# Third convolution of a four-layer graph network: column numbers from PSUM, turned one-hots through one bank

## The chip, the core and the metric

The kernel runs on one core of one Trainium2 chip. The metric is the device time of one execution in microseconds. The median of three runs is 2549.56 us.

A core has TensorE (PE; PEld is its weight load), VectorE (DVE), ScalarE (ACT), GpSimd (POOL) and SyncE (SP). Each has a queue of its own, and they meet at semaphores. SBUF is the memory on the chip that all of them use; TensorE writes its products into the eight banks of PSUM, and from there VectorE and ScalarE read.

## The reference

Four layers of graph network on 3125 nodes of 256 channels and 50000 edges, each a convolution over edges followed by a feed-forward block. The change is in the fourth layer's convolution, the third that sums over the edges (stage a3). It is an attention over edges with eight heads:

```python
h = jnp.einsum('nf,fhd->nhd', x, W)
a_src = jnp.sum(h * att_src, axis=-1)
a_dst = jnp.sum(h * att_dst, axis=-1)
e = jax.nn.leaky_relu(a_src[src] + a_dst[dst], NEG_SLOPE)
e_exp = jnp.exp(e - e_max[dst])
alpha = e_exp / (denom[dst] + 1e-16)
msg = h[src] * alpha[:, :, None]
out = jax.ops.segment_sum(msg, dst, num_segments=N)
```

The kernel takes a bound for each target node in place of the exact largest logit, and divides by the denominators after the sum instead of before it.

## The kernel before

Edges are sorted by target. They lie in 416 slots of 128 edges, a slot for edges of one tile of 128 target nodes. Eight slots are a group (GRP), so a stage has 52 groups, and four groups fill the ring G in the buffer BIG. Three stages sum over edges in this way: a1 and a2 for the two earlier convolutions, a3 for this one.

For a slot n of stage a3 the work is:

- GpSimd gathers 128 rows of 264 floats from the table in HBM into G, one indirect DMA per slot, with the indices from SRCI (L461). At the head of a group it waits until TensorE is done with the group that had this place of the ring.
- VectorE writes the one-hots of a group into OH4 (`onehot`, L2102): the column numbers 0 to 127, compared with the target's number within the tile (DREL). One instruction of 128x1024 for eight slots. OH4 lies in the buffer WA. The column numbers are in IOTA, in SBUF. Both other stages have them in a PSUM bank, through `columns(st)` and a matmul of `column_numbers(st)` ahead of the stage (their `onehot` is L1725).
- TensorE turns the one-hots (`turned`, L961), four into bank 4 and four into bank 5, and ScalarE copies each half into OHT, in the buffer WB (`copy_turned`, L1273).
- TensorE multiplies the turned one-hots with the targets' terms (`terms`, L970) into bank 6. With them and the gathered rows VectorE makes the logits (`logits`, L2113 to L2116), ScalarE takes their exponentials (`exps`, L1277), VectorE scales the rows by them (`scale`, L2125, one per slot).
- TensorE multiplies one-hot and scaled rows (L997) into bank k % 4, VectorE adds the bank to the accumulator ACC (L2221). A matmul waits for the add of four slots before it.

After most matmuls there is a `push` (L976): two bf16 matmuls on zeros into bank 7, whose result nobody reads.

The order is written out by hand. While a group g is summed, VectorE's queue holds, at the head, the one-hots of group g + 3; then the adds of its slots 0 and 1; at slot 2 the logits of group g + 1, which wait for the rows' landing; and from slot 4 on two scalings of group g + 1 ahead of each add. Where a tile's last slot was summed, divisions (L2161), biases (L2168), the residual (L2175) and statistics (L2182) of that tile stand at slots 0, 1 and 3 of the three groups that follow. TensorE's queue has the terms of group g + 1, a push, then the eight slots of g, and ahead of slot 4 the eight transposes of group g + 2 and a push. ScalarE has both copies of g + 2, then the exponentials of g + 1.

Of the kernel before, what the change touches and what calls it, by code (L numbers as in the profile page):

```python
# [8 lines left out]
ACT = mybir.ActivationFunctionType  # L9
# [3 lines left out]
P = 128  # L13
# [14 lines left out]
GRP = 8  # L28
NG = 4
# [98 lines left out]
def build(nc, a, out):  # L128
    ctx = ExitStack()
    with ctx:  # L130
# [5 lines left out]
        def sem(name):  # L136
            if name not in sems:
                sems[name] = ctx.enter_context(nc.semaphore(name))
            return sems[name]
# [15 lines left out]
        IDENT = sb("IDENT", [P, P])  # L155
        ONES = sb("ONES", [P, P])
        IOTA = sb("IOTA", [P, P])
# [27 lines left out]
        PB = [ctx.enter_context(nc.psum_tensor(f"PB{i}", [P, 512], F32)) for i in range(8)]  # L185
# [22 lines left out]
            return PB[(0, 1, 3, 5, 6, 7)[n // 2 % 6]] if st == "a1" else PB[(0, 1, 2, 4, 5, 6, 7)[n // 2 % 7]]  # L208

        def columns(st):  # L210
            return PB[2 if st == "a1" else 3][:, 0:P]

        def f0_bank(j):
# [51 lines left out]
        OH4, OHT = WA, WB  # L265
# [205 lines left out]
        def _(pe):  # L471
# [478 lines left out]
            def sum_attended(st):  # L950

                regs = [pe.alloc_register(f"{st}_win{k}") for k in range(GRP)]

                def turned(g, r, first):
                    pe.wait_ge(sem(f"{st}_oh"), g + 1)
                    for s in range(2):
                        if not first:
                            pe.wait_ge(sem(f"{st}_tpc"), 2 * g + s - 1)
                        for k in range(4):
                            o = (r * GRP + s * 4 + k) * P  # L960
                            mm = pe.transpose(PB[4 + s][:, k * P:(k + 1) * P], OH4[:, o:o + P], IDENT[:, :])  # L961
                        mm.then_inc(sem(f"{st}_turned"), 1)

                def terms(g, r, n0):
                    pe.wait_ge(sem(f"{st}_tpc"), 2 * g + 2)
                    pe.wait_ge(sem(f"{st}_z"), g + 1)
                    pe.load(regs, WHEAD[0:1, ds(n0, GRP)])
                    for k in range(GRP):
                        w = pe.snap(regs[k], min_val=0, max_val=(NT - 1) * 8)
                        mm = pe.matmul(PB[6][:, k * 16:k * 16 + 16].rearrange("p (a h) -> p a h", a=2), OHT[:, ((r % 2) * GRP + k) * P:((r % 2) * GRP + k + 1) * P],  # L970
                                       AD.rearrange("p (a n) -> p a n", a=2)[:, :, ds(w, 8)], start=True, stop=True)
                    mm.then_inc(sem(f"{st}_ad"), 1)

                def push():
                    for k in range(2):
                        pe.matmul(PB[7][:, 0:P], ZEROB[:, :], IDENTB[:, :], start=True, stop=True)  # L976

                pe.sem_inc(sem(f"{st}_mm"), BODY)
                turned(0, 0, True)
                pe.wait_ge(sem("g3_ad"), 1)  # L980
                turned(1, 1, False)
                terms(0, 0, 0)

                def body(i, end):
                    for q in range(NG):
                        g = i * NG + q
                        if q + 1 < end:
                            terms(g + 1, q + 1, (g + 1) * GRP)
                            push()
                        pe.wait_ge(sem(f"{st}_scaled"), g + 1)  # L990
                        for k in range(GRP):
                            if k == 4 and q + 2 < end:
                                turned(g + 2, (q + 2) % NG, False)
                                push()
                            n = i * BODY + q * GRP + k
                            pe.wait_ge(sem(f"{st}_acc"), BODY + n + 1 - 4)
                            pe.matmul(PB[k % 4][:, 0:ROW], OH4[:, (q * GRP + k) * P:(q * GRP + k + 1) * P],  # L997
                                      G[:, (q * GRP + k) * ROW:(q * GRP + k + 1) * ROW], start=True, stop=True).then_inc(sem(f"{st}_mm"), 1)
                            push()
                turns(pe, body)  # L1000
# [15 lines left out]
            for b in range(KB):  # L1016
                mm = pe.matmul(PB[0][0:1, b * P:(b + 1) * P], SMALL[:, 0:1], ONES[:, :], start=False, stop=(b == KB - 1))
# [14 lines left out]
        def _(act):  # L1032
# [237 lines left out]
            def copy_turned(g, r):  # L1270
                for s in range(2):
                    act.wait_ge(sem(f"{st}_turned"), 2 * g + s + 1)
                    act.activation(OHT[:, (r * 2 + s) * 512:(r * 2 + s + 1) * 512], PB[4 + s][:, :], ACT.Copy).then_inc(sem(f"{st}_tpc"), 1)  # L1273

            def exps(g, r):
                act.wait_ge(sem(f"{st}_z"), g + 2)
# [31 lines left out]
        def _(v):  # L1308
# [791 lines left out]

            def onehot(r, first):
                v.tensor_tensor(OH4[:, r * GRP * P:(r + 1) * GRP * P].rearrange("p (k n) -> p k n", k=GRP),  # L2102
                                IOTA[:, :].unsqueeze(1).to_broadcast([P, GRP, P]),
                                DREL[:, ds(first, GRP)].unsqueeze(2).to_broadcast([P, GRP, P]), ALU.is_equal).then_inc(sem(f"{st}_oh"), 1)

            def logits(g, r, gathered):
# [11 lines left out]
            def scale(g, r, first, count):  # L2118
# [7 lines left out]
                if first + count == GRP:  # L2126
                    ins.then_inc(sem(f"{st}_scaled"), 1)

            for r in range(3):
                onehot(r, r * GRP)  # L2130
            logits(0, 0, landed_before(st) + 16 * GRP)
# [225 lines left out]
```

## Time and profile before

| | us |
|---|---|
| median of three runs | 2549.56 |
| lowest and highest | 2548.27, 2552.58 |
| the profiled execution | 2539.35 |
| its span | 2537.6 |
| TensorE busy in the span | 2124.6 (84%) |
| VectorE busy | 1686.2 (66%) |
| GpSimd busy | 1311.3 (52%) |
| ScalarE busy | 562.0 (22%) |
| first gather of a3 starts, last one ends | 1721.9, 2276.2 |

The span runs from the first to the last instruction of one profiled execution. Shares of busy time are averages over stages with different limits. What a change in a3 does is read from the views of that stretch: which waits there are, how long one instruction of a line takes, and in the timeline what else runs at that moment.

### The profile page before, as it was taken

To read this page: it belongs to the slowest core of one execution; us is meant where nothing else is said; L and a number is where in the kernel's file an instruction comes from. 1 tells how busy PE (TensorE), PEld (TensorE's weight loads), DVE (VectorE), ACT (ScalarE), POOL (GpSimd) and SP (SyncE) were. 2 spreads that over 40 slices of the span, in tenths; PEclk is the share of its full clock that TensorE was granted. 3 is DMA by queue.
4 is the path that set the end of the run, shared out by engine and by line. 5 is a ranking of instruction groups with operands and counts; after the bars stand their busy time and mean duration, and the time that the engine had idled before them with its cause. 6 is when DMAs were issued, how large, how long until landed. Compare 5 with 4: busy or idle time off the path is not lost.

```text
span 2537.6 us, 35815 instructions
## 1 busy us (share of the span) xinstructions
PE 2124.6 (84%) x10818; PEld 1596.8 (63%) x10819; DVE 1686.2 (66%) x4704; ACT 562.0 (22%) x1129; POOL 1311.3 (52%) x1347
## 2 busy tenths in 40 slices
PE   3569957788888879558999899987999999986997
PEld 3447745555555537447877778866777777763775
DVE  4876326676757655857777788757788887773343
ACT  3523210111111111312333223321111111111231
POOL 7310027777777700177777776106777777760000
PEclk9789978989999987779999899997888888887999
DMA  7210034444444411465555555103333333331000
GB/s 198 67 30 5 29 91 112 116 114 126 120 120 116 126 60 66 151 179 158 158 157 159 157 153 146 35 32 106 102 101 104 102 105 100 99 94 38 11 21 20
DMA packets 118568, 252.62 MB, mean 100 GB/s; under 512 B 35491, under 2 KB 61469, under 8 KB 118414
## 3 DMA queue, kind: packets, MB, share of 16 engines
q0 software_dynamic: 70816, 206.43, 29.7%
q1 hardware_dynamic: 44382, 44.41, 5.6%
q8 instruction: 62, 1.02, 0.2%
q14 instruction: 92, 0.75, 0.1%
q10 hardware_dynamic: 3216, 0.01, 0.1%
HBM read 229.33 MB, written 21.43 MB: 99 GB/s over the span
## 4 chain that ended last, share of the span: by engine, by line
PE 48%; POOL 20%; DVE 13%; issue 11%; DMA 4%; ACT 3%; DVEq 1%; SPq 0%; POOLq 0%; ACTq 0%
POOL BIG L461 19%; PE PB L882 6%; PE PB L871 5%; PE PB L997 4%; PE PB L648 4%; PE PB L596 3%; PE PB L563 3%; PE PB L551 3%; DVE ACC L1736 2%; DMA BIG<-table,SRCI 2%; PE PB L590 2%; PE PB L645 2%; PE PB L814 2%; DVE ACC L2221 1%; PE PB L712 1%
## 5 line engine op out<-in xcount | busy, mean ns | idle before, releaser
L461 POOL DMA_INDIRECT BIG<-table,SRCI x832 | 827.1, 994 | 477.3 <-issue 240.7
L461 POOL DMA_INDIRECT BIG<-parts,SRCI x416 | 400.4, 962 | 310.8 <-DMA parts<-BIG 177.0
L1736 DVE TENSOR_TENSOR ACC<-ACC,PB 128x256 f32 x832 | 348.5, 419 | 248.2 <-PE PB L645 107.9
L997 PE MATMUL PB<-BIG,WA 128*128 128x264 f32 x832 | 341.8, 511 | 31.5 <-DVE BIG L2125 22.4
L645 PE MATMUL PB<-BIG,OH 128*128 128x256 f32 x832 | 243.3, 420 | 75.0 <-DVE ACC L1736 44.0
L648 PE MATMUL PB<-BIG,OH 128*128 128x256 bf16 x1248 | 180.2, 286 | 73.7 <-DMA SW<-in_L_ffn_b 28.5
L645 PEld LDWEIGHTS PB<-BIG,OH 128*128 128x128 f32 x832 | 150.5, 201 | 105.7 <-DVE ACC L1736 44.0
L648 PEld LDWEIGHTS PB<-BIG,OH 128*128 128x128 bf16 x1248 | 122.7, 102 | 129.3 <-issue 38.4
L2221 DVE TENSOR_TENSOR ACC<-ACC,PB 128x264 f32 x416 | 175.8, 423 | 29.2 <-PE PB L997 20.4
L871 PE MATMUL PB<-XT,WA 128*128 128x256 f32 (+1 forms) x832 | 192.8, 379 | 0.0
L882 PE MATMUL PB<-WB,HT 128*128 128x256 f32 x800 | 189.7, 380 | 1.1 <-DVE X L1993 0.7
L997 PEld LDWEIGHTS PB<-BIG,WA 128*128 128x128 f32 x832 | 157.7, 236 | 42.7 <-DVE ACC L2221 24.4
L976 PEld LDWEIGHTS PB<-IDENTB,ZEROB 128*128 128x128 bf16 x1034 | 117.2, 117 | 98.1 <-issue 40.4
L2125 DVE TENSOR_TENSOR BIG<-BIG 128x256 f32<-128x256 f32 x416 | 156.4, 416 | 10.0 <-ACT BIG L1277 9.9
L1273 ACT ACTIVATE WB<-PB 128x512 f32<-128x512 f32 x104 | 57.0, 595 | 476.8 <-PE PB L961 476.6
L871 PEld LDWEIGHTS PB<-XT,WA 128*128 128x128 f32 x832 | 151.4, 196 | 17.7
L976 PE MATMUL PB<-IDENTB,ZEROB 128*128 128x128 bf16 x1034 | 162.0, 244 | 0.0
L882 PEld LDWEIGHTS PB<-WB,HT 128*128 128x128 f32 x800 | 144.6, 190 | 21.4 <-issue 4.7
L1239 ACT ACTIVATE HT<-PB,B 128x256 f32<-128x256 f32 (+1 forms) x208 | 85.4, 463 | 202.9 <-PE PB L871 202.7
L1725 DVE TENSOR_TENSOR OH<-PB,DREL 128x1024 f32<-128x1024 f32 (+1 forms) x104 | 126.0, 1213 | 0.9 <-PE PB L676 0.9
L970 PE MATMUL PB<-SMALL,WB 128*128 x832 | 109.5, 274 | 9.1 <-issue 6.4
L970 PEld LDWEIGHTS PB<-SMALL,WB 128*128 128x128 f32 x832 | 105.7, 206 | 13.9 <-issue 13.7
(465 smaller groups left out, 3266.2 us busy)
## 6 DMA issues: line engine op xcount, KB each, us to landing
BIG<-table,SRCI POOLq DMA_INDIRECT x832
BIG<-parts,SRCI POOLq DMA_INDIRECT x416
table<-ACC SPq DMA_DIRECT2D x10, 660.0 KB, 3.4
swtab<-HT SPq DMA_DIRECT2D x25, 256.0 KB, 2.2
BIG<-swtab SPq DMA_DIRECT2D x25, 256.0 KB, 4.1
parts<-BIG SPq DMA_DIRECT2D x5, 960.0 KB, 4.1
X<-in_x SPq DMA_DIRECT2D x1, 3072.0 KB
out<-X SPq DMA_DIRECT2D x4, 640.0 KB
```

The lines of the kernel that those rows point to most:

```text
L461: g.indirect_dma_start(out=ring[:, k * width:(k + 1) * width], out_offset=None, in_=rows, in_offset=bass.IndirectOffsetOnAxis(ap=SRCI[:, n ...
L645: mm = pe.matmul(to, OH[:, h * P:(h + 1) * P], G[:, r * ROW:r * ROW + D], start=True, stop=True)
L648: mm = pe.matmul(to, OHB[:, h * P:(h + 1) * P], GT[:, r * W3 + part * D:r * W3 + (part + 1) * D], start=(part == 0), stop=(part == 2))
L871: mm = pe.matmul(PB[4 + e % 2][:, h * HTW:h * HTW + m * P], WA[:, (e * KB + b) * D + h * P:(e * KB + b) * D + (h + 1) * P], XT[:, b * CW + ...
L882: mm = pe.matmul(PB[6 + u % 2][:, t * D:(t + 1) * D], HT2[:, (e % 4 * KB + h) * HTW + t * P:(e % 4 * KB + h) * HTW + (t + 1) * P], WB[:, ( ...
L970: mm = pe.matmul(PB[6][:, k * 16:k * 16 + 16].rearrange("p (a h) -> p a h", a=2), OHT[:, ((r % 2) * GRP + k) * P:((r % 2) * GRP + k + 1) * P],
L976: pe.matmul(PB[7][:, 0:P], ZEROB[:, :], IDENTB[:, :], start=True, stop=True)
L997: pe.matmul(PB[k % 4][:, 0:ROW], OH4[:, (q * GRP + k) * P:(q * GRP + k + 1) * P], G[:, (q * GRP + k) * ROW:(q * GRP + k + 1) * ROW], start ...
L1725: v.tensor_tensor(oh[:, g % 2 * GRP * P:(g % 2 + 1) * GRP * P].rearrange("p (k n) -> p k n", k=GRP), columns(st).unsqueeze(1).to_broadcast ...
L1736: v.tensor_tensor(dst, dst, bank[:, k % 2 * D:(k % 2 + 1) * D], ALU.add).then_inc(sem(f"{st}_acc"), 1)
L2125: ins = v.tensor_tensor(chans, chans, row[:, D:D + 8].unsqueeze(2).to_broadcast([P, 8, 32]), ALU.mult)
L2221: v.tensor_tensor(dst, dst, PB[k % 4][:, 0:ROW], ALU.add).then_inc(sem(f"{st}_acc"), 1)
```

## The change

`columns("a3")` names bank 5, and TensorE fills it with the column numbers ahead of the stage. The one-hots of a3 compare with that bank instead of IOTA, and VectorE waits once for it ahead of the first one.

That takes bank 5 from the turned one-hots. Both halves of a group go through bank 4 now: the four transposes of the first half stand behind slot 0, those of the second behind slot 3. Each half waits for the copy of the half before it, and each has a push behind it. ScalarE's queue keeps its order and reads both halves from bank 4.

```diff
         def columns(st):
+            if st == "a3":
+                return PB[5][:, 0:P]
             return PB[2 if st == "a1" else 3][:, 0:P]
...
-                def turned(g, r, first):
-                    pe.wait_ge(sem(f"{st}_oh"), g + 1)
-                    for s in range(2):
-                        if not first:
-                            pe.wait_ge(sem(f"{st}_tpc"), 2 * g + s - 1)
-                        for k in range(4):
-                            o = (r * GRP + s * 4 + k) * P
-                            mm = pe.transpose(PB[4 + s][:, k * P:(k + 1) * P], OH4[:, o:o + P], IDENT[:, :])
-                        mm.then_inc(sem(f"{st}_turned"), 1)
+                def turned(g, r, s, first):
+                    if s == 0:
+                        pe.wait_ge(sem(f"{st}_oh"), g + 1)
+                    if not first:
+                        pe.wait_ge(sem(f"{st}_tpc"), 2 * g + s)
+                    for k in range(4):
+                        o = (r * GRP + s * 4 + k) * P
+                        mm = pe.transpose(PB[4][:, k * P:(k + 1) * P], OH4[:, o:o + P], IDENT[:, :])
+                    mm.then_inc(sem(f"{st}_turned"), 1)
...
+                column_numbers(st)
                 pe.sem_inc(sem(f"{st}_mm"), BODY)
-                turned(0, 0, True)
+                turned(0, 0, 0, True)
+                turned(0, 0, 1, False)
                 pe.wait_ge(sem("g3_ad"), 1)
-                turned(1, 1, False)
+                for s in range(2):
+                    turned(1, 1, s, False)
                 terms(0, 0, 0)
...
-                            if k == 4 and q + 2 < end:
-                                turned(g + 2, (q + 2) % NG, False)
+                            if k in (1, 4) and q + 2 < end:
+                                turned(g + 2, (q + 2) % NG, k // 4, False)
                                 push()
...
-                    act.activation(OHT[:, (r * 2 + s) * 512:(r * 2 + s + 1) * 512], PB[4 + s][:, :], ACT.Copy).then_inc(sem(f"{st}_tpc"), 1)
+                    act.activation(OHT[:, (r * 2 + s) * 512:(r * 2 + s + 1) * 512], PB[4][:, :], ACT.Copy).then_inc(sem(f"{st}_tpc"), 1)
...
-                                IOTA[:, :].unsqueeze(1).to_broadcast([P, GRP, P]),
+                                columns(st).unsqueeze(1).to_broadcast([P, GRP, P]),
...
+            v.wait_ge(sem("columns"), 3)
             for r in range(3):
                 onehot(r, r * GRP)
```

TensorE's queue within a group of the loop, before: slot 0 with its bank PB0, and on to the transposes of the group after next (WA holds the one-hots, PB7 takes the pushes; "ISA" and "REGISTER_ALU" are register work).

```order
L997 MATMUL PB0<-BIG,WA 128x264 [waits a3_acc]
L976 MATMUL PB7<-IDENTB,ZEROB 128x128 x2
L996 REGISTER_ALU
L997 MATMUL PB1<-BIG,WA 128x264 [waits a3_acc]
...
L958 ISA [waits a3_oh]
L961 MATMUL PB4<-IDENT,WA 128x128 [waits a3_tpc]
L961 MATMUL PB4<-IDENT,WA 128x128 x3
L961 MATMUL PB5<-IDENT,WA 128x128 [waits a3_tpc]
L961 MATMUL PB5<-IDENT,WA 128x128 x3
L976 MATMUL PB7<-IDENTB,ZEROB 128x128 x2
```

The same place in the changed kernel.

```order
L1002 MATMUL PB0<-BIG,WA 128x264 [waits a3_acc]
L978 MATMUL PB7<-IDENTB,ZEROB 128x128 x2
...
L960 REGISTER_ALU [waits a3_oh]
L963 MATMUL PB4<-IDENT,WA 128x128 [waits a3_tpc]
L963 MATMUL PB4<-IDENT,WA 128x128 x3
L978 MATMUL PB7<-IDENTB,ZEROB 128x128 x2
L1001 REGISTER_ALU
L1002 MATMUL PB1<-BIG,WA 128x264 [waits a3_acc]
...
L963 MATMUL PB4<-IDENT,WA 128x128 [waits a3_tpc]
L963 MATMUL PB4<-IDENT,WA 128x128 x3
L978 MATMUL PB7<-IDENTB,ZEROB 128x128 x2
```

Four transposes and a push now stand between slot 0 (PB0) and slot 1 (PB1); the other four stay where all eight were.

TensorE's queue ahead of the loop, before: two groups are turned, their halves in turn through banks 4 and 5, then the terms of group 0 follow.

```order
L1008 MATMUL PB0<-SMALL,ONES 128x8 [waits g3_umax]
L961 MATMUL PB4<-IDENT,WA 128x128 [waits a3_oh]
L961 MATMUL PB4<-IDENT,WA 128x128 x3
L961 MATMUL PB5<-IDENT,WA 128x128 x4
L961 MATMUL PB4<-IDENT,WA 128x128 [waits a3_tpc,a3_oh,g3_ad]
...
L961 MATMUL PB5<-IDENT,WA 128x128 [waits a3_tpc]
```

The same place in the changed kernel, with the matmul that fills bank 5 (L678).

```order
L1013 MATMUL PB0<-SMALL,ONES 128x8 [waits g3_umax]
L678 MATMUL PB5<-IOTA,IDENT 128x128
L963 MATMUL PB4<-IDENT,WA 128x128 [waits a3_oh]
L963 MATMUL PB4<-IDENT,WA 128x128 x3
L963 MATMUL PB4<-IDENT,WA 128x128 [waits a3_tpc]
...
L963 MATMUL PB4<-IDENT,WA 128x128 [waits a3_tpc,a3_oh,g3_ad]
...
L963 MATMUL PB4<-IDENT,WA 128x128 [waits a3_tpc]
```

The second half of group 0, which waited for nothing, now waits for ScalarE's copy (a3_tpc), as all later halves do.

## Rows read from the trace of the kernel before

**Rows 1.** The page: chain of waits by line, and one of the costliest groups.
```profile
POOL BIG L461 19%; PE PB L882 6%; PE PB L871 5%; PE PB L997 4%; PE PB L648 4%; PE PB L596 3%; PE PB L563 3%; PE PB L551 3%; DVE ACC L1736 2%; DMA BIG<-table,SRCI 2%; PE PB L590 2%; PE PB L645 2%; PE PB L814 2%; DVE ACC L2221 1%; PE PB L712 1%
...
L1273 ACT ACTIVATE WB<-PB 128x512 f32<-128x512 f32 x104 | 57.0, 595 | 476.8 <-PE PB L961 476.6
```

**Rows 2.** Waits within 1722 to 2276 us: in all, times, longest.
```profile
POOL BIG L461 <- issue: 118.8, 390, 0.3
DVE TMP L2113 <- DMA BIG<-table,SRCI: 61.0, 48, 2.8
...
DVE BIG L2125 <- ACT BIG L1277: 9.9, 11, 1.8
...
POOL BIG L461 <- PE PB L997: 7.6, 25, 0.3
```

**Rows 3.** Instruction groups of 1721.9 to 2276.2 us: busy us, mean ns, idle before.
```profile
L461 POOL DMA_INDIRECT BIG<-table,SRCI x416 | 427.8, 1028 | 250.2 <-DMA table<-ACC 123.8 <-issue 118.8 <-PE PB L997 7.6
```

**Rows 4.** L461 from 1720 us on: ns least/median/most, first and last start.
```profile
L461 POOL DMA_INDIRECT BIG<-table,SRCI x416: 942/947/2275, 1721.9 to 2275.2; - x139
```

**Rows 5.** Timeline of a3, three places: start us, us, engine, line.
```profile
1858.19 0.95 POOL L461 DMA_INDIRECT BIG<-table,SRCI  x1 [0.30 <-issue]
...
1858.34 1.21 DVE L2102 TENSOR_TENSOR WA<-IOTA,DREL 128x1024 f32<-128x1024 f32 x1
...
1867.04 1.04 POOL L461 DMA_INDIRECT BIG<-table,SRCI  x1 [0.30 <-issue]
...
1878.71 0.75 DVE L2125 TENSOR_TENSOR BIG<-BIG 128x256 f32<-128x256 f32 x2
1878.81 1.47 POOL L461 DMA_INDIRECT BIG<-table,SRCI  x1 [0.30 <-issue]
...
1879.72 1.22 DVE L2102 TENSOR_TENSOR WA<-IOTA,DREL 128x1024 f32<-128x1024 f32 x1
...
1880.58 1.18 POOL L461 DMA_INDIRECT BIG<-table,SRCI  x1 [0.30 <-issue]
...
1890.88 1.22 DVE L2102 TENSOR_TENSOR WA<-IOTA,DREL 128x1024 f32<-128x1024 f32 x1
...
2189.85 1.22 DVE L2102 TENSOR_TENSOR WA<-IOTA,DREL 128x1024 f32<-128x1024 f32 x1
2189.95 1.94 POOL L461 DMA_INDIRECT BIG<-table,SRCI  x1 [0.30 <-issue]
```

**Rows 6.** Timeline of a1, around one of its one-hots.
```profile
708.47 1.22 DVE L1725 TENSOR_TENSOR OH<-PB,DREL 128x1024 f32<-128x1024 f32 x1
708.48 0.94 POOL L461 DMA_INDIRECT BIG<-table,SRCI  x1 [0.30 <-issue]
```

**Rows 7.** Instruction groups of 361 to 887 us, stage a1.
```profile
L461 POOL DMA_INDIRECT BIG<-table,SRCI x416 | 399.3, 960 | 227.1 <-issue 121.9 <-DMA table<-ACC 100.6 <-PE PB L645 4.6
```

**Rows 8.** Timeline of a3, one group and the next one's first matmul.
```profile
1860.78 0.43 DVE L2221 TENSOR_TENSOR ACC<-ACC,PB 128x264 f32 x1
...
1862.20 0.22 DVE L2113 TENSOR_TENSOR TMP<-BIG,PB 128x64 f32<-128x64 f32 x1 [0.99 <-DMA BIG<-table,SRCI]
...
1862.37 1.04 PE L961 MATMUL PB<-IDENT,WA 128*128 128x128 f32 x8
...
1863.25 0.28 PE L976 MATMUL PB<-IDENTB,ZEROB 128*128 128x128 bf16 x2
...
1863.36 0.66 PE L997 MATMUL PB<-BIG,WA 128*128 128x264 f32 x2
...
1863.99 0.26 ACT L1277 ACTIVATE BIG<-TMP 128x64 f32<-128x64 f32 x1
...
1864.48 0.75 DVE L2125 TENSOR_TENSOR BIG<-BIG 128x256 f32<-128x256 f32 x2
...
1868.40 1.20 PE L997 MATMUL PB<-BIG,WA 128*128 128x264 f32 x2 [0.25 <-DVE BIG L2125]
```

**Rows 9.** Busy time by stretch: us, engines, granted clock, DMA share, GB/s.
```profile
1878.70:1885.50 6.80, 6.26 (x25) 4.43 (x25) 5.28 (x15) 0.00 (x0) 5.47 (x5) 0.50 0.37 99
```

## The prediction

> **What bounds the kernel now.** The page comes first: 19% of the chain of waits are the row gathers of L461 on GpSimd, more than any other line [rows 1]. The change touches only the third convolution's sum (stage a3), so the list of waits is read for that stage. GpSimd is idle ahead of a gather 390 times for 118.8 us in all and 25 times for 7.6 us, in both rows 0.3 us at the most [rows 2]. That 0.30 is the turn-round from one gather to the next: none of the 416 waited for a free ring slot. From 1721.9 to 2276.2 GpSimd runs end to end, 427.8 us busy [rows 3] and 126.4 us of turn-rounds, 554.2 us. VectorE follows: its logits (L2113) wait 48 times for a landing, 61.0 us [rows 2]. So the stage ends a fixed tail after the last gather, and what a gather loses the kernel gains, as long as the followers keep up.
>
> **Why gathers are long.** The median gather takes 0.947 us, the mean 1.028 [rows 3, 4]: 427.8 - 416 x 0.947 = 33.9 us are excess. The timeline shows where it sits. The gather of 2189.95 starts 0.10 us into a one-hot (L2102, 1.22 us from 2189.85) and takes 1.94 us: it ends 0.82 us after the one-hot does. The gather of 1880.58 starts late in the one-hot of 1879.72, takes 1.18 and again ends 0.82 us after it. The gather of 1878.81 starts beside the scaling (L2125, both inputs in BIG), takes 1.47 and ends 0.82 us after that pair. But the gather of 1858.19, 0.15 us ahead of a one-hot, takes 0.95 [rows 5]. So a gather is held at its start while VectorE runs an operation with both inputs in SBUF. The first convolution's one-hot (L1725) does the same work but reads the column numbers from PSUM, and there the gather of 708.48, 0.01 us into it, takes 0.94 us [rows 6]. In the timelines of a1 and a2, 93 gathers start inside a one-hot, this row's pattern, and none takes over 0.95; in a3 28 do, and none takes under 1.16. The mean gather of a1 is 960 ns [rows 7]. The edit gives a3 this form.
>
> The Trainium skill has both sides of it on its page "SBUF — State Buffer", section "Who interferes with whom". A VectorE instruction with two SBUF inputs contends with a GpSimd instruction that reads SBUF, it says, and the held gathers agree. The same section infers that tensor_tensor takes only the shared read interface while descriptor generation needs the write interface; by that the one-hot would hold no gather and the sum below would be 0. The rows show gathers held by tensor_tensor, so the measurement decides.
>
> **The change part by part.** (1) The one-hot reads its column numbers from PSUM. VectorE pays nothing, 1.22 us in both forms [rows 5, 6]. GpSimd gains. In the timeline 24 gathers end 0.82 us after a one-hot: ten like the one of 2189.95 (1.94 to 1.97 us, 1.00 over 0.947), 10.0 us; two between the patterns, 1.51 and 1.55, 1.2 us; twelve like the one of 1880.58 (1.16 to 1.18), 2.8 us. Together **14.0 us**. The other 19.9 us of excess belong to the scaling and to the divisions and biases of finished tiles, and stay. Something comes back: a freed gather starts elsewhere and can meet one of these, on average 19.9 / 416 = 0.05 us each, for 24 of them 1.2 us. The bounds: two gathers, of up to 2.275 us [rows 4], began inside a one-hot too and were then held by a bias; they may drop by 1.3 each, 2.6 us more. On the other side the scaling may meet more gathers, priced below.
>
> (2) The turned one-hots. Before, eight transposes and one push (two bf16 matmuls on zeros that keep TensorE busy) stood behind slot 3; now four and a push stand behind slot 0, and four and a push behind slot 3. That is one push more per group. Eight transposes take 0.88 us at full clock (1862.37 to 1863.25), a push 0.11 (to 1863.36) [rows 8]; at half clock (1.2 of 2.4 GHz) both double. So slot 1's matmul comes 0.44 + 0.11 = 0.55 us later at full clock, 1.10 at half. Half clock is what TensorE has at the head of most groups (28 stretches of 3.4 us in the stage, 13 of 6.8 like that of [rows 9]), so 1.10 is the value. Behind it waits VectorE's add of slot 1, and behind that in its queue the next group's logits. Before, this add started at 1860.78 and the logits at 1862.20, after 0.99 us idle until the landing [rows 8]. Now the add starts at 1861.88 and the logits could go 0.41 later, 1862.29, 0.09 us later than before. The cover of 0.99 us is used up nearly to the last; without it each microsecond here would be paid 52 times. Groups that divide or bias a finished tile add slot 1 later anyway, and groups at full clock need only 0.55.
>
> ScalarE is the other queue: the exponentials (L1277) stand behind both copies of the turned halves. The second half is finished one push later, so the exponential goes from 1863.99 to at most 1864.10 and is done, 0.26 us later, at 1864.36, ahead of the scaling at 1864.48 [rows 8]. Hidden. In the 13 groups with 6.8 us of half clock it is on the path (the scaling waits 9.9 us for it in 11 waits) [rows 2] and a push costs 0.22, 2.9 us in all. The next group, then at full clock, gives it back: waits for landings average 61.0 / 48 = 1.27 us [rows 2]. TensorE itself had 0.25 us idle before 1868.40 [rows 8] and needs 0.11 of it.
>
> (3) One bank for both halves makes each half wait for the copy of the one before. In the loop three slots lie between them and a copy takes 0.595 us [rows 1]: nothing. In the prologue four halves go one after another, each 0.88 (half clock) + 0.6 + some hand-over; two more such steps than before, 3 us until the first logits. GpSimd, with a ring of four groups ahead of it, does not see it, and the following landing waits take it up. The bank is filled, and the wait for it met, before the first gather: nothing.
>
> **Sum.** -14.0 + 1.2 + 0.6 (the last group's followers end between 0 and 1.1 us later than before) = -12.2 us. The profiled execution took 2539.35 us, its span of 2537.6 and 1.75 around it; the median of the runs is 2549.56, 10.2 above. GpSimd paces the stage in either, so the same 12.2 come off: 2527.1 for a profiled one, **2537.4 us** for the median.
>
> **The rivals.** *Other holders take the gain.* In a quiet group the scaling costs GpSimd 0.19 us, two gathers like that of 1867.04 (1.04 and, ahead of it, 1.03); in the group of the 1.47 it is 0.62, a 1.05 ahead of it included [rows 5]. The phase between gathers and scaling is set by the landing, and VectorE's cover is now used up, so it may wander. If half of the 52 groups go from 0.19 to 0.62, 11 us come back: 2548; with a smaller share 2543 to 2548. Against it: the phase moves by 0.09 only. Chance 15%.
>
> *More gain.* The two held through a bias go as well, -16.6, and with a luckier phase some of the 19.9: 2530 to 2534. Chance 13%.
>
> *It does not do what it says*: the other input, DREL, is still read from SBUF, and one is enough; or the section's inference holds. Then nothing changes on GpSimd: 2549.6. Against it stand the 93 gathers of a1 and a2, whose one-hots read DREL too. Chance 4%.
>
> *Slower: TensorE becomes the bound.* From 1878.7 to 1885.5 the clock was at half, and the one-hots that head the groups, at 1879.72 and 1890.88, are 11.16 us apart [rows 5, 9], with the extra push 11.4. The average group has 554.2 / 52 = 10.66 us, the point from which this decides. Today such a group is followed by a quick one. If the work moved to the head of the group made 6.8 us of half clock the rule, the stage would take 52 x 11.4 = 593 us: 2588; if a quarter of that way is gone, 2559. Against it: the work fills TensorE rather than empties it. Chance 8%.
>
> **How the numbers follow.** Forecast 60%, with a range of its own of 2534 to 2542; the rivals 15, 13, 4 and 8%. 2530 to 2550 leaves out the slower case and the outermost of the large gains. A measurement of this kernel tells 0.2% (5.1 us) from no change. Faster by more: 60 + 13 + 3 of the 15, 0.76. Within: 12 + 4, 0.16. Slower: 0.08.
>
> **What would show it.** In the changed kernel the mean gather of a3 should be close to 0.998 us (1.028 - 12.8 / 416) and no gather beside a one-hot over 1.0; first to last gather should take 541 to 542 us with gaps of 0.30; the logits' wait for landings should fall from 61 to about 30 us while the adds wait more for TensorE. I am wrong if the excess of 33.9 us stays, whoever holds the gathers, or if GpSimd's gaps behind L997 grow beyond 0.30, which is TensorE as the bound.

## The result: 1.1% faster, more than forecast

The changed kernel takes 2517.96 us, the median of 9 runs (2513.65 to 2528.55). Ten runs of the kernel before beside it have a median of 2547.2 (2541.5 to 2556.97). The ratio is 0.9889, with a 95% interval of 0.987 to 0.9908. The forecast was 2537.4 with 2530 as the lower end: the sign and the place were right, the size was not, and the measured time lies below the range.

| | before | after |
|---|---|---|
| median beside each other, us | 2547.2 | 2517.96 |
| profiled execution | 2539.35 | 2521.13 |
| its span | 2537.6 | 2519.4 |
| a3, first gather's start to last one's end | 554.3 | 536.3 |
| mean gather in a3, ns | 1028 | 985 |
| from there to the end of the span | 261.4 | 259.7 |

The profiled execution became 18.2 us shorter, and stage a3 alone 18.0. Nothing else takes part: its first gather starts 1.5 us later and the tail is 1.7 us shorter. The medians say 29 us. The prediction missed both numbers, and for two separate reasons: it had 12.2 us for the profiled execution, and it carried the distance from there to the median over unchanged.

The page of the changed kernel, the shares of the chain of waits by engine and by line (beside [rows 1]).

```profile
span 2519.4 us, 36067 instructions
...
PE 47%; POOL 19%; DVE 14%; issue 11%; DMA 3%; ACT 3%; DVEq 1%; SPq 0%; POOLq 0%; ACTq 0%
POOL BIG L463 19%; PE PB L884 6%; PE PB L873 5%; PE PB L650 4%; PE PB L598 3%; PE PB L565 3%; DVE ACC L1741 3%; PE PB L553 3%; PE PB L1002 3%; PE PB L592 2%; PE PB L647 2%; PE PB L816 2%; DMA BIG<-table,SRCI 2%; PE PB L714 1%; DVE ACC L2227 1%
```

Instruction groups of a3 (1723.4 to 2259.7 us) in the changed kernel: count, busy us, mean ns, idle before (beside [rows 3]).

```profile
L463 POOL DMA_INDIRECT BIG<-table,SRCI x416 | 409.8, 985 | 251.2 <-DMA table<-ACC 124.8 <-issue 121.5 <-PE PB L1002 4.9
...
L2227 DVE TENSOR_TENSOR ACC<-ACC,PB 128x264 f32 x401 | 169.5, 423 | 48.5 <-PE PB L1002 43.0 <-DVE ACC L2227 2.8 <-issue 0.2
```

The gathers still run end to end: none of the gaps between them is over 0.31 us. They lost 427.8 - 409.8 = 18.0 us of their own duration, which is the stage's whole gain. The median gather did not change (beside [rows 4]), so it is the held ones that went.

```profile
L463 POOL DMA_INDIRECT BIG<-table,SRCI x416: 942/946/1480, 1723.4 to 2258.7; - x139
```

The longest is 1.48 now, a gather beside the scaling; before it was 2.275. Two places in the timeline of the changed kernel show the one-hot (L2107) with a gather at its start, and with a gather at its end.

```profile
1946.58 1.21 DVE L2107 TENSOR_TENSOR WA<-PB,DREL 128x1024 f32<-128x1024 f32 x1
1946.67 0.95 POOL L463 DMA_INDIRECT BIG<-table,SRCI  x1 [0.30 <-issue]
...
1905.55 1.22 DVE L2107 TENSOR_TENSOR WA<-PB,DREL 128x1024 f32<-128x1024 f32 x1
...
1906.65 0.94 POOL L463 DMA_INDIRECT BIG<-table,SRCI  x1 [0.30 <-issue]
...
1906.68 0.43 DVE L2174 TENSOR_TENSOR ACC<-ACC,CSTB 128x256 f32 x1
```

A gather that starts 0.09 us into the one-hot takes 0.95; with the same phase it took 1.94 before [rows 5]. Of 52 gathers that start within a one-hot, none is held. The one-hot itself takes 1.21 to 1.22 us, as before.

The waits within the stage (1723.5 to 2259 us) in the changed kernel: in all, times, longest (beside [rows 2]).

```profile
POOL BIG L463 <- issue: 121.5, 399, 0.3
DVE ACC L2227 <- PE PB L1002: 43.0, 54, 1.8
DVE TMP L2118 <- DMA BIG<-table,SRCI: 20.9, 24, 1.6
...
DVE BIG L2130 <- ACT BIG L1282: 9.9, 15, 1.0
DVE TMP L2118 <- PE PB L972: 8.0, 1, 8.0
POOL BIG L463 <- PE PB L1002: 4.9, 16, 0.3
```

VectorE waits for landings 20.9 us where it was 61.0, and its adds wait 43.0 us for TensorE where it was 16.4. The slack that VectorE had ahead of a landing was spent, and GpSimd's gaps did not grow.

The busy time by stretch shows the two parts that matter, with the granted clock behind the engines' columns (PE, PEld, DVE, ACT, POOL). First the changed kernel.

```profile
1723.40:2259.70 536.30, 488.34 (x3156) 388.95 (x3157) 435.98 (x1192) 72.45 (x156) 409.78 (x416) 0.85 0.39 105
2259.70:2519.40 259.70, 211.11 (x891) 156.76 (x889) 100.58 (x276) 63.15 (x127) 0.00 (x0) 0.92 0.07 22
```

The kernel before, the same view.

```profile
1721.90:2276.20 554.30, 508.20 (x3059) 397.13 (x3059) 440.27 (x1193) 66.85 (x156) 427.79 (x416) 0.81 0.38 102
2276.20:2537.60 261.40, 212.72 (x890) 157.08 (x888) 100.54 (x275) 63.26 (x127) 0.00 (x0) 0.92 0.07 22
```

The clock in a3 rose from 0.81 to 0.85. Since GpSimd paces the stage in either kernel, that is no part of the gain; the experiments confirm it below.

### The profile page after: what moved, and what is told of

It is laid out like the page before. It is cut to its first block, busy times and chain, and to the rows that moved or that the text cites. A ratio compares the mean times of both kernels' runs of the same rounds, so it can differ in the third digit from the quotient of the medians.

```text
span 2519.4 us, 36067 instructions
## 1 busy us (share of the span) xinstructions
PE 2100.3 (83%) x10920; PEld 1587.0 (63%) x10921; DVE 1682.9 (67%) x4704; ACT 567.1 (23%) x1129; POOL 1290.5 (51%) x1347
## 4 chain that ended last, share of the span: by engine, by line
PE 47%; POOL 19%; DVE 14%; issue 11%; DMA 3%; ACT 3%; DVEq 1%; SPq 0%; POOLq 0%; ACTq 0%
POOL BIG L463 19%; PE PB L884 6%; PE PB L873 5%; PE PB L650 4%; PE PB L598 3%; PE PB L565 3%; DVE ACC L1741 3%; PE PB L553 3%; PE PB L1002 3%; PE PB L592 2%; PE PB L647 2%; PE PB L816 2%; DMA BIG<-table,SRCI 2%; PE PB L714 1%; DVE ACC L2227 1%
## 5 line engine op out<-in xcount | busy, mean ns | idle before, releaser
L463 POOL DMA_INDIRECT BIG<-table,SRCI x832 | 808.1, 971 | 478.2 <-issue 242.2
L1002 PE MATMUL PB<-BIG,WA 128*128 128x264 f32 x832 | 310.9, 472 | 29.4 <-DVE BIG L2130 19.0
L978 PEld LDWEIGHTS PB<-IDENTB,ZEROB 128*128 128x128 bf16 x1134 | 123.1, 112 | 85.4 <-issue 21.5
L1002 PEld LDWEIGHTS PB<-BIG,WA 128*128 128x128 f32 x832 | 145.6, 219 | 41.2 <-DVE ACC L2227 20.0
L978 PE MATMUL PB<-IDENTB,ZEROB 128*128 128x128 bf16 x1134 | 170.5, 236 | 0.0
L1278 ACT ACTIVATE WB<-PB 128x512 f32<-128x512 f32 x104 | 62.1, 597 | 449.9 <-PE PB L963 449.9
L1730 DVE TENSOR_TENSOR OH<-PB,DREL 128x1024 f32<-128x1024 f32 (+1 forms) x104 | 126.0, 1213 | 0.9 <-PE PB L678 0.9
L972 PEld LDWEIGHTS PB<-SMALL,WB 128*128 128x128 f32 x832 | 105.8, 206 | 13.9 <-issue 13.9
```

The costliest lines, as they stand in the source:

```text
L463: g.indirect_dma_start(out=ring[:, k * width:(k + 1) * width], out_offset=None, in_=rows, in_offset=bass.IndirectOffsetOnAxis(ap=SRCI[:, n ...
L1730: v.tensor_tensor(oh[:, g % 2 * GRP * P:(g % 2 + 1) * GRP * P].rearrange("p (k n) -> p k n", k=GRP), columns(st).unsqueeze(1).to_broadcast ...
```

## Experiments

Two theories stood against each other at first. **Gathers:** the whole gain is the one-hot's column numbers in PSUM, and the order of TensorE's work is worth nothing. **TensorE:** part of it is the new order, or the higher clock that came with it. Later a third question arose: why 18 us in one execution and 29 between the medians.

### One part at a time

**The new order without the PSUM column numbers.** The bank is filled and the turned halves go through bank 4; only the one-hot's source is undone.

```diff
-                                columns(st).unsqueeze(1).to_broadcast([P, GRP, P]),
+                                IOTA[:, :].unsqueeze(1).to_broadcast([P, GRP, P]),
```

> The changed order of the transposes (halves through bank 4, behind slot 0 and slot 3, one more push), but the one-hots compare with IOTA in SBUF as before. Theory H (a gather is held while VectorE runs an operation with both inputs in SBUF, and the one-hot's holds are the whole gain): no gain, mean gather of a3 about 1.028 us, stage from first to last gather about 554 us, time within 0.3% of the kernel before. Theory O (the gain comes from the new order on TensorE and from the push): the time is that of the changed kernel, about 1.1% faster than before, gathers still at 1.028.

Measured: 2546.61 us (12 runs) beside 2545.86, ratio 1.0005 (0.9992 to 1.0018). The stage takes 556.2 us. Its instruction groups (1721.3 to 2277.5 us):

```profile
L463 POOL DMA_INDIRECT BIG<-table,SRCI x416 | 429.8, 1033 | 251.5 <-DMA table<-ACC 125.1 <-issue 123.1 <-PE PB L1002 3.3
...
L2107 DVE TENSOR_TENSOR WA<-IOTA,DREL 128x1024 f32<-128x1024 f32 x52 | 62.9, 1213 | 0.1
```

The order of TensorE's work gains and costs nothing that these runs can tell: the interval reaches 0.2% to either side. The one-hot takes 1213 ns with IOTA here, and 1.21 to 1.22 us with the bank. From this kernel to the changed one the only difference is the source of the column numbers, and the gathers lose 429.8 - 409.8 = 20.0 us.

**The column numbers without the new place.** Both halves still share bank 4 but stand behind slot 3 one after the other, with one push, so that TensorE waits there for ScalarE's copy.

```diff
-                            if k in (1, 4) and q + 2 < end:
-                                turned(g + 2, (q + 2) % NG, k // 4, False)
+                            if k == 4 and q + 2 < end:
+                                turned(g + 2, (q + 2) % NG, 0, False)
+                                turned(g + 2, (q + 2) % NG, 1, False)
                                 push()
```

> The changed kernel, but both halves of the turned one-hots stand behind slot 3, one after the other through bank 4, with one push as before; the column numbers are in bank 5. TensorE waits there for ScalarE's copy of the first half, about 0.75 us per group. H: the mean gather is 0.985 us as in the changed kernel, and if GpSimd still sets the pace the gain stays at 1.1%; if TensorE becomes the bound (9.96 + 0.75 = 10.7 us per group at half clock for a third) the stage takes 550 to 556 us and the gain is gone. O: slower than before by some tenths of a per cent, since the order is worse and the source does nothing.

Measured: 2524.27 us (6 runs), ratio 0.9919 (0.9902 to 0.9935). The stage takes 535.3 us. Its waits and its gathers:

```profile
DVE BIG L2131 <- ACT BIG L1283: 56.2, 39, 2.4
...
PE PB L963 <- ACT WB L1279: 36.5, 53, 0.8
```

```profile
L463 POOL DMA_INDIRECT BIG<-table,SRCI x416 | 408.9, 983 | 251.4 <-DMA table<-ACC 125.0 <-issue 120.3 <-PE PB L1003 6.1
```

TensorE waits 36.5 us for copies, the scaling 56.2 us for the exponentials where it was 9.9, and the gathers take what they take in the changed kernel. TensorE did not become the bound: GpSimd keeps the pace even so. The granted clock was 0.893 in this stage, so TensorE was quicker than I had reckoned from groups at half clock. The three slots between the halves spare waits that the stage doesn't pay for. The ratio is 0.3% above the changed kernel's 0.9889 and its interval meets that one's only at the edge; since the two did not run beside each other, a small cost outside the stage's run of gathers is not ruled out. In the profiled execution stage a2 was 6 us longer than in the changed kernel (541.4 against 535.2); the edit doesn't touch it.

The pure form of this, column numbers in PSUM with the turned halves left in banks 4 and 5, finds no free bank, since each of the eight has a use in this stage; it wasn't tried.

**Without the extra push.**

```diff
                                 turned(g + 2, (q + 2) % NG, k // 4, False)
-                                push()
+                                if k == 4:
+                                    push()
```

> The changed kernel without the added push behind the first half of the transposes. H: same as the changed kernel within 0.2% (the push is 0.11 to 0.22 us off GpSimd's path). A theory in which the added push raises the granted clock of TensorE: slower than the changed kernel by 0.3% or more, with the granted clock of a3 back from 0.85 towards 0.81.

Measured: 2523.7 us (6 runs), ratio 0.9918 (0.9902 to 0.9935); the changed kernel had 0.9889 (0.987 to 0.9908). The expected 0.2% is exceeded, and the intervals overlap by a little; the two stand side by side further down. The stage takes 535.0 us (gathers 408.5 us, mean 982), at a clock of 0.829 against 0.854. A lower clock and a stage of the same length: the clock isn't where the gain is.

### The other holder removed too

If gathers are held by whatever reads two SBUF operands, the scaling must let go of them as well when its weights come from PSUM. ScalarE writes the exponentials a second time, into the free part of bank 5.

```diff
                 act.wait_ge(sem(f"{st}_z"), g + 2)
+                act.activation(PB[5][:, P + (r % 2) * 64:P + (r % 2 + 1) * 64],
+                               TMP[:, (r % 2) * 64:(r % 2 + 1) * 64], ACT.Exp).then_inc(sem(f"{st}_exp"), 1)
...
-                    v.wait_ge(sem(f"{st}_exp"), g + 1)
+                    v.wait_ge(sem(f"{st}_exp"), 2 * g + 2)
...
-                    ins = v.tensor_tensor(chans, chans, row[:, D:D + 8].unsqueeze(2).to_broadcast([P, 8, 32]), ALU.mult)
+                    ins = v.tensor_tensor(chans, chans, PB[5][:, P + (r % 2) * 64 + k * 8:P + (r % 2) * 64 + k * 8 + 8].unsqueeze(2).to_broadcast([P, 8, 32]), ALU.mult)
```

> The changed kernel, and ScalarE writes the exponentials a second time, into the free half of bank 5, from where the scaling reads them: the scaling too has one input in SBUF only. H: gathers at 0.947 to 0.95 us, nothing left to hold them but the finished tiles' operations; GpSimd's run goes from 536 to 521 us. Whether the time follows depends on the others: -15 us against the changed kernel if they keep up, -5 or less if TensorE and VectorE, which now wait for the landing only 20.9 us, set the pace. A rival in which any VectorE access to SBUF holds gathers: no change of the mean gather, 0.985.

Measured: 2510.89 us (5 runs), ratio 0.9872 (0.9853 to 0.9891). The stage takes 521.7 us, 14.6 less than in the changed kernel. Its instruction groups (1717.7 to 2239.3 us) and its gathers' durations:

```profile
L463 POOL DMA_INDIRECT BIG<-table,SRCI x416 | 395.2, 950 | 250.3 <-DMA table<-ACC 123.9 <-issue 120.0 <-PE PB L1002 6.4
...
L2132 DVE TENSOR_TENSOR BIG<-BIG,PB 128x256 f32<-128x256 f32 x408 | 151.4, 412 | 15.0 <-ACT BIG L1284 14.6
```

```profile
L463 POOL DMA_INDIRECT BIG<-table,SRCI x416: 942/946/1192, 1717.7 to 2238.4; - x139
```

The mean is 4 ns above the median: hardly anything is held any more. In the timeline a gather now starts well inside the scaling and takes its 0.95.

```profile
1899.98 0.74 DVE L2132 TENSOR_TENSOR BIG<-BIG,PB 128x256 f32<-128x256 f32 x2
...
1900.62 0.95 POOL L463 DMA_INDIRECT BIG<-table,SRCI  x1 [0.30 <-issue]
```

So the 15.8 us of excess that the change left were the scaling's, nearly all of them: 1.3 are left. The second activation on ScalarE lengthens the scaling's wait for exponentials from 9.9 to 14.6 us, and no gather waits for that. The stage gained the 15 us that were expected; the medians show only 7 of them here, and 8 in the second series below. Where the rest goes is open.

### Both kernels again

> The kernel before, profiled a second time. If one profile is a fair sample, a3 takes 552 to 557 us from first to last gather and the mean gather is 1.02 to 1.035 us. If the first profile was a lucky one (it took 2539 us, the median of the runs 2547), this one shows the rest: a longer a3, up to 564 us, if the loss is there, or other stages that are longer.

> The changed kernel once more, beside the others of this call. Ratio to before 0.987 to 0.991 as at first, if the push matters (the kernel without it had 0.9918); 0.990 to 0.993 if both are the same and the first comparison was on the low side. Mean gather 0.98 to 0.99 us.

Measured: the changed kernel 2522.43 us (4 runs) beside 2546.81, ratio 0.9908 (0.9893 to 0.9922); the profiled execution of the kernel before 2547.41. Its instruction group (1725.3 to 2286.5 us):

```profile
L461 POOL DMA_INDIRECT BIG<-table,SRCI x416 | 434.7, 1045 | 250.9 <-DMA table<-ACC 124.5 <-issue 118.5 <-PE PB L997 7.9
```

The same program, the same 416 gathers, and 6.9 us more than in [rows 3]. The stage took 561.1 us instead of 554.3. The changed kernel's stage took 534.3 (407.9 us of gathers, mean 981), close to its 536.3. From this pair the gain in a3 is 26.8 us, and not 18.0. The second of the two expectations came true: the first profile of the kernel before was a lucky one.

### The biases out of the way

This edits the kernel before. The prediction had put long gathers that end beside a bias (L2168) to the bias's account. Here the biases stand behind the add of slot 0 and no longer right behind the one-hot.

```diff
                     if k == 0:
                         if fresh is not None:
                             inverted(fresh)
-                        if one is not None:
-                            biased_out(one, 0)
-                            biased_out(one, 1)
+                    if k == 1 and one is not None:
+                        biased_out(one, 0)
+                        biased_out(one, 1)
```

> The kernel before, with the two biases of finished tiles (both inputs in SBUF) moved behind the add of slot 0, so that one operation with a PSUM input lies between the one-hot and them. Theory C (a gather that starts at the end of the one-hot is passed on from one holder to the next; the 1.26 us of seven gathers and the 2.27 of two are the one-hot's price too): these gathers go back to 0.95, and the 2.27 to 1.95; mean gather 1.028 to about 1.02, 3 to 5 us less in a3, ratio 0.998 to 0.999. Theory B (the biases hold gathers by themselves): they hold as many in the new place, mean gather unchanged.

Measured: 2543.12 us (12 runs) beside 2546.81, ratio 0.9987 (0.9975 to 0.9999). The gathers of a3 that took over 1.1 us, sorted by duration (number, and excess over 0.947 us in all). Those of 1.0 to 1.1 us are left out: 68 to 79 of them and 6.5 to 7.6 us in each of the four executions.

| us | before, first | before, again | biases later | changed kernel |
|---|---|---|---|---|
| 1.1 to 1.2 | 18, 3.9 | 25, 5.4 | 19, 4.1 | 15, 3.0 |
| 1.2 to 1.4 | 7, 2.2 | 7, 2.2 | 0, 0 | 1, 0.3 |
| 1.4 to 1.7 | 15, 8.0 | 19, 10.0 | 9, 4.7 | 12, 6.3 |
| 1.7 to 2.1 | 10, 10.0 | 11, 11.0 | 21, 20.8 | 0, 0 |
| over 2.1 | 2, 2.7 | 4, 5.3 | 0, 0 | 0, 0 |

All gathers of 1.26 us (six; the seventh in the row 1.2 to 1.4 is one beside the scaling, 1.21 us) and those of 2.27 us are gone with the bias that followed the one-hot, as theory C had it. Theory B is out: in their new place the biases hold four gathers, for 0.5 us. But the gathers that a one-hot holds from its start on are 21 here. They were 12 and 15 in these two executions of the kernel before, the 2.27 us ones included, and 18 in the third, further down.

```profile
1906.60 1.22 DVE L2102 TENSOR_TENSOR WA<-IOTA,DREL 128x1024 f32<-128x1024 f32 x1
1906.70 1.96 POOL L461 DMA_INDIRECT BIG<-table,SRCI  x1 [0.31 <-issue]
```

The gathers take 430.9 us in all, between the first execution of the kernel before and the second, so this profile alone can't tell the gain. The medians are 3.7 us apart (the interval allows 0.3 to 6.4), as theory C forecast; what was taken away comes to 3.2 us by the first profile, six times 0.32 and four times 0.33. Whether the 21 come of the edit or of the same scatter that gave 12, 15 and 18 is not shown; the profiled execution, at 2550.81 us, was the slowest of the twelve.

### Half of the dose

The changed kernel, with IOTA as the source in every other group of the loop: 28 of the 52 one-hots read PSUM, 24 read SBUF.

```diff
-                                columns(st).unsqueeze(1).to_broadcast([P, GRP, P]),
+                                (IOTA[:, :] if sbuf else columns(st)).unsqueeze(1).to_broadcast([P, GRP, P]),
...
-                        onehot((g + 3) % NG, n0 + 3 * GRP)
+                        onehot((g + 3) % NG, n0 + 3 * GRP, g % 2 == 1)
```

> The changed kernel, but in the loop every other group's one-hots compare with IOTA in SBUF again (the three ahead of the loop read PSUM). A dose of a half: H gives a mean gather half way between 0.985 and 1.033, about 1.01 us, a3 about 546 us, and the profiled execution 2526 to 2533 us; gathers of 1.9 us beside SBUF one-hots only.

Measured: 2532.35 us in the one execution. Its instruction groups (1723.2 to 2269.9 us):

```profile
L463 POOL DMA_INDIRECT BIG<-table,SRCI x416 | 420.3, 1010 | 251.6 <-DMA table<-ACC 125.1 <-issue 123.4 <-PE PB L1002 3.0
...
L2107 DVE TENSOR_TENSOR WA<-PB,DREL 128x1024 f32<-128x1024 f32 x28 | 34.0, 1219 | 0.1
L2107 DVE TENSOR_TENSOR WA<-IOTA,DREL 128x1024 f32<-128x1024 f32 x24 | 29.3, 1219 | 0.0
```

Mean 1010, halfway between 1033 with all in SBUF and 985 with none; 546.7 us, halfway between 556.2 and 536.3. Sixteen gathers are held at a one-hot, for 9.4 us, against 37 and 21.2 us where all one-hots read SBUF. All sixteen start beside one of the 24 that read IOTA, none beside the 28 that read the bank. In this one execution the loss follows the number of one-hots with two SBUF operands.

### A third time, side by side

> The kernel before, a third profile. If the holds depend on where gathers and one-hots happen to meet, the mean gather is again another, between 1.025 and 1.05 us, and the span follows it; all other stages stay within 3 us.

> The changed kernel beside its version without the added push and the one with the scaling's weights in PSUM, on one chip. H: ratio to before 0.989 to 0.992.

> The changed kernel without the added push, once more. If the push does nothing: its interval and that of the changed kernel of this call overlap nearly whole (0.989 to 0.993). If it is worth 0.1 to 0.3%, the ratio is that much higher again, as it was against the first two runs of the changed kernel (0.9918 against 0.9889 and 0.9908).

> The version with both holders gone from the main loop, once more. If its gain is real: 0.985 to 0.989, below the changed kernel of this call by 0.2 to 0.5%, mean gather 0.950 us, first to last gather 522 us.

Measured beside 2546.94 us:

| | runs, median us | ratio (95%) | a3 us | mean gather ns |
|---|---|---|---|---|
| before | 1, 2544.79 | | 560.7 | 1044 |
| changed kernel | 5, 2518.78 | 0.9898 (0.9881 to 0.9915) | 533.4 | 978 |
| without the extra push | 6, 2519.8 | 0.9903 (0.9886 to 0.9919) | 535.7 | 984 |
| weights from PSUM too | 4, 2510.49 | 0.9863 (0.9842 to 0.9884) | 521.3 | 949 |

The durations of L461 in the third execution of the kernel before:

```profile
L461 POOL DMA_INDIRECT BIG<-table,SRCI x416: 942/947/2283, 1720.3 to 2280.1; - x139
```

The kernel before is near 561 us a second time, so the first profile was the odd one of three. The extra push makes no difference that these runs can tell: 0.9898 and 0.9903. The version with the weights in PSUM is the fastest of all, in both series: 2510.5 us, 8.3 below the changed kernel in the medians here and 12.1 in a3 of the profiled executions. The intervals of the two ratios still overlap, but none of its four runs (up to 2515.42) reaches the changed kernel's five (from 2517.32).

## Why the prediction missed

**GpSimd paces the stage: right.** Its gaps stayed at 0.30 us, and the kernel gained what the gathers lost, in the first pair to 0.2 us.

**The one-hot in PSUM form holds no gather: right**, and it is the whole gain. With the order of TensorE's work changed but not the source, the ratio is 1.0005.

**"In a3 28 do, and none takes under 1.16": an incomplete reading.** It leaves out the gathers that start in the last 0.12 us of a one-hot. By the records 51 gathers of the kernel before start inside one. The 28 start at least 0.34 us ahead of its end. Of the other 23, 17 take 0.94 to 0.96 us, like this one, and six take 1.26 to 1.27.

```profile
1858.34 1.21 DVE L2102 TENSOR_TENSOR WA<-IOTA,DREL 128x1024 f32<-128x1024 f32 x1
...
1859.44 0.95 POOL L461 DMA_INDIRECT BIG<-table,SRCI  x1 [0.30 <-issue]
...
1859.47 0.24 DVE L2150 TENSOR_SCALAR SMALL<-ACC 128x8 f32 x2
```

The Trainium skill says on its page "SBUF — State Buffer", section "Who interferes with whom", that a VectorE instruction with two SBUF inputs contends with a GpSimd instruction that reads SBUF, and that one with at most one SBUF input, outside the 2-port performance modes, does not. The runs agree: mean gather 1033 ns with IOTA, 985 with the bank. The same section infers that tensor_tensor takes only the read interface while descriptor generation needs the write interface. The prediction took this to mean that no gather would be held and the ratio would be 1, which was part of its third rival. It was 0.9889. But these gathers also read their indices, from SRCI in SBUF, so the rule on reads is enough for what the runs show. Whether the writing of descriptors is held too, no run here tells apart.

**The term of -14.0 us: this step failed.** It was too small by 5.6 us. It counted a gather for the one-hot only if it *ended* 0.82 us after it. Counted by where a gather *starts*, the same trace gives 34 held gathers and 19.6 us. The missing ten are all followed by a bias. Two examples of the kernel before:

```profile
1772.70 1.22 DVE L2102 TENSOR_TENSOR WA<-IOTA,DREL 128x1024 f32<-128x1024 f32 x1
1772.80 2.27 POOL L461 DMA_INDIRECT BIG<-table,SRCI  x1 [0.30 <-issue]
...
1773.83 0.42 DVE L2168 TENSOR_TENSOR ACC<-ACC,CSTB 128x256 f32 x1
...
1912.17 1.21 DVE L2102 TENSOR_TENSOR WA<-IOTA,DREL 128x1024 f32<-128x1024 f32 x1
...
1913.27 1.27 POOL L461 DMA_INDIRECT BIG<-table,SRCI  x1 [0.30 <-issue]
1913.31 0.41 DVE L2168 TENSOR_TENSOR ACC<-ACC,CSTB 128x256 f32 x1
```

The bias's recorded start is 0.09 us ahead of the one-hot's recorded end, so nothing lies between them, and the bias takes over the gather that the one-hot holds. Two gathers of 2.27 us are of this kind, 2.65 us of excess, and two of 1.50 that start later in the one-hot, 1.1 us. The second kind starts in the last 0.12 us of the one-hot: six of 1.26 or 1.27 us, 1.9 us. All ten end 0.82 us after the *bias*, so I booked them to the bias and wrote that they stay. For the second kind the bias alone is not enough: in the changed kernel the gather of 1906.65 starts 0.03 us ahead of a bias, like that of 1913.27 with 0.04, and takes 0.94 instead of 1.27. Nor is the one-hot alone: the 17 above start at the same place with no bias behind, and go free. It takes both in a row. I had the 2.27 us ones as an extra of 2.6 us in a rival, and the others not at all.

**The other 19.9 us stay, 1.2 come back: partly right.** By the same rule of 0.82 us the scaling cost 13.9 us before and 15.4 after, 1.5 come back. Together: -19.6 + 1.5 = -18.1, measured -18.0 us of gathers. What I forecast from these terms was -12.8. The excess left is 15.8 us, not 21.1, and the mean gather 985 ns, not 998. The check "no gather beside a one-hot over 1.0" came true.

**"The same 12.2 come off" the median: the second step that failed, and the larger.** The profiled execution was 10.2 us below its median, and I treated that as an offset that stays. In the changed kernel the profiled execution is 3.2 us *above* its median. Of the 19.4 us between forecast and result, the terms make 6.0 (12.2 against 18.2) and this offset 13.4. With the right count of gathers alone the forecast would have been 2531.4, still inside the range. Of the 10.2 us, 2.4 were the median of only three runs; ten put it at 2547.2. Most of the rest lies in the gathers. Counted by starts in each execution:

| | held at one-hots | excess there, us | all excess, us | a3, us |
|---|---|---|---|---|
| before, first profile | 34 | 19.6 | 33.8 | 554.3 |
| before, second | 41 | 23.4 | 40.7 | 561.1 |
| before, third | 41 | 25.6 | 40.3 | 560.7 |
| changed, three times | 0 | about 0 | 15.8, 13.9, 13.0 | 536.3, 534.3, 533.4 |

The gain in a3 is 18.0 us in the first pair, 26.8 and 27.3 in the others, and the ratios of the medians (0.9889, 0.9908, 0.9898 of 2547) say 28, 23 and 26. So the time that the holds cost depends on where gathers happen to start, and it varies from one execution to the next by 7 us; the execution on which the sum was made was a lucky one. What moves the starts from one execution to the next no run here shows.

**The cover of 0.99 us: right.** In the timeline of the changed kernel slot 1's add waits for TensorE and the logits follow directly. (By [rows 8] the add ends 0.11 us later than the logits' old start, and not 0.09; nothing hangs on it.)

```profile
1918.61 1.19 PE L1002 MATMUL PB<-BIG,WA 128*128 128x264 f32 x2
...
1919.94 0.43 DVE L2227 TENSOR_TENSOR ACC<-ACC,PB 128x264 f32 x1 [1.50 <-PE PB L1002]
...
1920.28 0.21 DVE L2118 TENSOR_TENSOR TMP<-BIG,PB 128x64 f32<-128x64 f32 x1
```

The landing wait fell to 20.9 us, further than the forecast of about 30, and the followers' delay was never handed to a gather. ScalarE stayed hidden: the scaling waits 9.9 us for it, as before, without the 2.9 us more that were reckoned. The prologue came out as reckoned, the first logits waiting 8.0 us where it was 5.2, with the stage's end untouched. The 0.6 us for the followers' end did not show: the tail of the unchanged kernel alone lies between 259.2 and 262.1 us.

**The slower rival: wrong in its reasoning.** It took 11.4 us as the length of a group at half clock. The kernel with both halves behind slot 3 gave TensorE 36.5 us of waits for copies and stayed at 535 us. The clock rose where the chance of 8% rested on its falling: the 13 stretches of 6.8 us at half clock became 9 in the changed kernel. What the stage would take with half clock as the rule, no run shows.

## What to carry to other kernels

Where GpSimd issues row gathers back to back, look for VectorE instructions with both inputs in SBUF and give them one input from PSUM, all of them if you can. To price a holder, go through the gathers that start while it runs and add up their excess, and don't stop at those that end with it, since one holder hands a gather over to the next. And where a loss depends on how two engines happen to meet, take it from several executions, and never carry the distance of one profile from its median over to another kernel: the excess was 33.8 us in one profile here, 40.7 and 40.3 in two others.

## What was not expected of the hardware

- **A hold is handed on.** A gather held by one instruction waits on through the next one with two SBUF inputs: 2.27 us with one-hot and bias in a row, 1.27 us for one that starts 0.04 us ahead of a bias and within the one-hot, but 0.94 us for one that starts 0.03 us ahead of a bias after a one-hot from PSUM.
- **A gather is held some 0.13 us after its recorded start**, by an estimate from two figures. It ends 0.82 us after its holder where it takes 0.947 undisturbed, 0.13 less; and 17 gathers that start in the last 0.12 us of a one-hot with no bias behind it are not held.
- **The loss varies between executions of one program**: 427.8, 434.7 and 434.2 us for the same 416 gathers; 409.8, 407.9 and 407.0 in the changed kernel.
- **The granted clock in a3 followed none of the times.** 0.81 and 0.82 before, 0.834 with the new order alone, 0.829 without the extra push (twice), 0.854 to 0.877 changed, 0.893 with both halves behind slot 3. The two kernels with 0.829 and 0.893 took 535.0 and 535.3 us. Why the clock differs between them stays open; here nothing hung on it.
